# Another order of work on every engine in the second layer of a two-layer AdaLN model

## The diff under test

On VectorE, stage 4's scaling of the Wv product (`dx = mix_ps * rg`) moves ahead of the copy of kv, and its result (`xbs`, L1334) to right behind that copy. The low part of h (`hl`) moves from ahead of the second norm's statistics to behind that norm's `minus_mean`. The mix `xk` and the mix `xr` are taken apart, with `kd2` between them. On TensorE the exponentials' sum (`esum`) moves from ahead of the second turning of q and k to behind Wv; the wait of the o products for the statistics moves from the first bank to the second; the second norm's spread moves ahead of the products of q and k; and the wait of Wk for the receptance is taken bank by bank. On ScalarE `h3` moves ahead of the store of the result and the sigmoids of the keys. On GpSimd the second norm's `rstd` moves ahead of the next sample's presum.

```diff
             norm_presum(pool, ln3, i3, xbs[:, r, :, :])
+        if 3 in live:
+            norm_rstd(pool, ln3, i3, minus_half)
         if -1 in live:
...
             norm_presum(pool, ln0, ja, x)
-        if 3 in live:
-            norm_rstd(pool, ln3, i3, minus_half)
         if 2 in live:
...
             qk_sigmoid(i, r, range(KT))
+        if 3 in live:
+            act.wait_ge(ln3.s_add, i3 + 1)
+            wait_reuse(act, s["xk"], i3)
+            for k in range(KT):
+                modulated(cur3[:, :], h3[:, k, 1:T + 1], hx3, CB, SB, k).then_inc(s["h3"], 1)
         if 4 in live:
...
             act.copy(f2[:, :], flow_ps[0][:, 0:P]).then_inc(s["s2c"], 1)
-        if 3 in live:
-            act.wait_ge(ln3.s_add, i3 + 1)
...
         if 2 in live:
...
                       bc(pb[:, :].unsqueeze(1), [P, NS, KT]), ALU.mult).then_inc(s["gp"], 1)
+    def mixed(dst, mu, done):
+        for k in range(KT):
+            last = dve.scalar_tensor_tensor(out=dst[:, k, :], in0=dx[:, k, :], scalar=mu[:, k:k + 1],
+                                            in1=h3[:, k, 0:T], op0=ALU.mult, op1=ALU.add)
+        last.then_inc(s[done], 1)
     def turn(i, r, live):
...
             dve.tensor_tensor(fg[:, :, :], sas[:, r2, :, :], sis[:, r2, :, 0, :], ALU.mult).then_inc(s["fg"], 1)
+        if 4 in live:
+            dve.wait_ge(s["rg"], i4 * KT + KT)
+            for m in range(KT):
+                dve.wait_ge(s["v2"], i4 * KT + m + 1)
+                last = dve.tensor_tensor(dx[:, m, :], mix_ps[m][:, :], rg[:, m, :], ALU.mult)
+            last.then_inc(s["vr"], 1)
         if 2 in live:
...
                               bc(bd[:, :].unsqueeze(1), [P, KT, P]), ALU.mult).then_inc(s["kv"], 1)
-        if 0 in live:
-            dve.wait_ge(s["h0"], i * KT + KT)
-            dve.wait_ge(s["hh"], i * KT + KT)
-            dve.tensor_tensor(hl[:, :, :], h0[:, :, :], hh[:, :, :].bitcast(F32), ALU.subtract).then_inc(s["hl"], 1)
+        if 4 in live:
+            dve.wait_ge(s["vr"], i4 + 1)
+            dve.wait_ge(s["gb4"], i4 + 1)
+            for m in range(KT):
+                last = dve.scalar_tensor_tensor(out=xbs[:, r4, m, :], in0=dx[:, m, :], scalar=gb4[:, m:m + 1],
+                                                in1=xbs[:, r4, m, :], op0=ALU.mult, op1=ALU.add)
+            last.then_inc(s["y"], 1)
         if 3 in live:
...
                                      in1=bc(rs[:, :].unsqueeze(1), [P, TT, H]), op0=ALU.mult, op1=ALU.mult).then_inc(s["fo"], 1)
+        if 3 in live:
+            norm_minus_mean(dve, ln3, i3)
+        if 0 in live:
+            dve.wait_ge(s["h0"], i * KT + KT)
+            dve.wait_ge(s["hh"], i * KT + KT)
+            dve.tensor_tensor(hl[:, :, :], h0[:, :, :], hh[:, :, :].bitcast(F32), ALU.subtract).then_inc(s["hl"], 1)
         if -1 in live:
             norm_presum_squares(dve, ln0, ja)
-        if 3 in live:
-            norm_minus_mean(dve, ln3, i3)
         if 1 in live:
...
             dve.reciprocal(sis[:, r1, :, :, :].rearrange("p t a (g e) -> p t (a g) e", e=HG), by_head(flow_ps[1])).then_inc(s["si"], 1)
-        if 4 in live:
-            dve.wait_ge(s["rg"], i4 * KT + KT)
...
         if 3 in live:
...
                                   bc(fo[:, :, g * HG:(g + 1) * HG].unsqueeze(3), [P, TT, HG, HD]), ALU.mult).then_inc(s["ot"], 1)
+        if 3 in live:
+            dve.wait_ge(s["h3"], i3 * KT + KT)
+            dve.tensor_tensor(dx[:, :, :], h3[:, :, 1:T + 1], h3[:, :, 0:T], ALU.subtract).then_inc(s["dx"], 1)
+            dve.wait_ge(s["dx"], i3 + 1)
+            mixed(xr, mur, "xr")
         if 1 in live:
...
         if 3 in live:
-            dve.wait_ge(s["h3"], i3 * KT + KT)
-            dve.tensor_tensor(dx[:, :, :], h3[:, :, 1:T + 1], h3[:, :, 0:T], ALU.subtract).then_inc(s["dx"], 1)
...
+            mixed(xk, muk, "xk")
         if 3 in live:
...
         mm.then_inc(s[ready], 1)
-    def mix(i, name, xh, xl, ready):
+    def mix(i, name, xh, xl, ready, free=None):
         for m in range(KT):
+            if free is not None:
+                pe.wait_ge(s[free], i * KT + m + 1)
             for k in range(KT):
...
             norm_spread(pe, ln0, i, qkv_ps, ident)
+        if 1 in live:
+            turn_qk(i1, r1, range(KT, 2 * KT))
+        if 4 in live:
+            pe.wait_ge(s["k2l"], i4 + 1)
+            mix(i4, "Wv", kh, kl, "v2")
         if 2 in live:
...
             pe.matmul(out_ps[1][:, 0:H], ones, es[:, :], start=True, stop=True).then_inc(s["esum"], 1)
-        if 1 in live:
-            turn_qk(i1, r1, range(KT, 2 * KT))
...
         if 1 in live:
...
             pe.wait_ge(s["kv"], i2 + 1)
-            if 3 in live:
-                pe.wait_ge(ln3.s_mean, i3 + 1)
             for g in range(KT):
...
                     pe.wait_ge(s["rs"], i2 + 1)
+                    if 3 in live:
+                        pe.wait_ge(ln3.s_mean, i3 + 1)
                 for t in range(TT):
...
                 mm.then_inc(s["o_ps"], 1)
+        if 3 in live:
+            wait_reuse(pe, s["vr"], i3)
+            norm_spread(pe, ln3, i3, mix_ps, ident)
         if 0 in live:
...
             qk_products(i, range(KT))
-        if 3 in live:
-            wait_reuse(pe, s["vr"], i3)
-            norm_spread(pe, ln3, i3, mix_ps, ident)
         if 0 in live:
...
             pe.wait_ge(s["kl"], i3 + 1)
-            pe.wait_ge(s["rg"], i3 * KT + KT)
-            mix(i3, "Wk", kh, kl, "k_ps")
+            mix(i3, "Wk", kh, kl, "k_ps", "rg")
         if 2 in live:
...
```

More of the change, by code:

```diff
@@ L1208, in turn @@
                     act.copy(f2[:, :], flow_ps[0][:, 0:P]).then_inc(s["s2c"], 1)
-                if 3 in live:
-                    act.wait_ge(ln3.s_add, i3 + 1)
-                    wait_reuse(act, s["xk"], i3)
-                    for k in range(KT):
-                        modulated(cur3[:, :], h3[:, k, 1:T + 1], hx3, CB, SB, k).then_inc(s["h3"], 1)
                 if 2 in live:
@@ L1476, in turn @@
                     norm_spread(pe, ln0, i, qkv_ps, ident)
[L1477 to L1481, removed]
                 if 1 in live:
@@ L1487, in turn @@
                     mix(i4, "Wv", kh, kl, "v2")
+                if 2 in live:
+                    pe.wait_ge(s["es"], i2 + 1)
+                    wait_reuse(pe, s["attn"], i2 * KT)
+                    pe.matmul(out_ps[1][:, 0:H], ones, es[:, :], start=True, stop=True).then_inc(s["esum"], 1)
                 if 1 in live:
```

## The program it belongs to

```python
h = layernorm(x) * (1 + ca) + sa
q, k = sigmoid(h @ Wq + bq), sigmoid(h @ Wk_ + bk)      # 16 heads of 16 channels
v = h @ Wv_ + bv
sink_in  = 1 / sum((q + eps) * (sum_n(k) + eps))
src_out  = 1 / sum((k + eps) * (sum_n(q) + eps))
sink     = sum((q + eps) * (sum_n(k * src_out) + eps)) + eps
source   = clip(sum((k + eps) * (sum_n(q * sink_in) + eps)) + eps, -1, 1)
kv  = k.T @ (v * softmax_n(source) * 512)
o   = (q * sink_in) @ kv * sigmoid(sink)
x   = x + ga * (o @ proj + pb)
h   = layernorm(x) * (1 + cb) + sb
gap = h - h_of_the_token_before
xr, xk = h_of_the_token_before + mu_r * gap, h_of_the_token_before + mu_k * gap
x   = x + gb * sigmoid(xr @ Wr) * (relu(xk @ Wk) ** 2 @ Wv)
```

## Baseline

| what | value |
|---|---|
| time, median of 3 runs (lowest to highest) | 2350.55 us (2348.44 to 2352.83) |
| the profiled execution: its own time, and its span | 2348.38 us, 2346.6 us |
| busy, whole span: TensorE, VectorE, ScalarE, GpSimd | 91%, 61%, 45%, 28% |
| busy in 250 us of the second layer's loop (1990 to 2240): TensorE, VectorE, ScalarE, GpSimd | 234.70, 177.36, 148.89, 74.02 us |
| TensorE's granted clock in that stretch | 0.98 |
| start of the o products (L1519) in two turns that follow one another | 2080.93 and 2119.37 us |
| the exponentials' sum (L1481) in one turn, on TensorE | 0.37 us |
| the result of stage 4 (L1334), both halves, on VectorE | 1.55 us |

### Profiler output for the unedited kernel

One profiled execution on the slowest core, in us unless ns is written; L12 is line 12 of the kernel. 1 busy time (PEld: TensorE's weight loads), 2 busy tenths in 40 slices (PEclk: granted clock), 3 DMA queues, 4 the chain that ended last, 5 costly groups with the idle time before them and its releaser, 6 DMA issues. The chain is left out here.

```text
span 2346.6 us, 32103 instructions
## 1 busy us (share of the span) xinstructions
PE 2131.7 (91%) x11280; PEld 1728.4 (74%) x11280; DVE 1441.6 (61%) x2618; ACT 1060.9 (45%) x1686; POOL 648.5 (28%) x460
## 2 busy tenths in 40 slices
PE   4599999999999999999999999993789999999965
PEld 4478787877877787778778787782677787777754
DVE  1566676666666666666666666642467776777764
ACT  1444444444344444444444444422556666565622
POOL 0033233332332333323233333331122322232221
PEclk9799999999999999999999999996899999999987
DMA  2100000000000000000000000001001010101010
GB/s 108 56 10 10 10 19 11 10 19 11 10 10 10 20 10 10 20 10 9 11 10 19 11 10 19 1 10 61 28 24 50 28 56 28 54 27 54 19 37 18
DMA packets 16598, 55.31 MB, mean 24 GB/s; under 512 B 3232, under 2 KB 3744, under 8 KB 16160
## 3 DMA queue, kind: packets, MB, share of 16 engines
q10 hardware_dynamic: 11520, 41.95, 5.0%
q1 hardware_dynamic: 4896, 11.06, 1.4%
HBM read 36.23 MB, written 16.78 MB: 23 GB/s over the span
## 5 line engine op out<-in xcount | busy, mean ns | idle before, releaser
L458 POOL TENSOR_TENSOR a_silu<-a_silu,a_route_w_spread 128x512 f32<-128x512 f32 x128 | 171.8, 1342 | 601.5 <-ACT a_silu L388 601.5
L388 ACT ACTIVATE a_silu<-a_bank 128x512 f32<-128x512 f32 x256 | 152.7, 596 | 327.6 <-PE a_bank L849 302.1
L462 POOL TENSOR_TENSOR a_act_sum<-a_silu 128x512 f32<-128x512 f32 x128 | 176.0, 1375 | 235.7 <-DVE a_silu L710 235.7
L399 ACT CAST a_act_sum_hi<-a_act_sum 128x512 fp32r<-128x512 f32 x128 | 79.3, 619 | 281.7 <-POOL a_act_sum L462 280.0
L702 DVE TENSOR_TENSOR a_silu<-a_bank,a_silu 128x512 f32<-128x512 f32 x128 | 88.2, 689 | 126.0 <-PE a_bank L52 103.1
L716 DVE TENSOR_TENSOR a_act_sum_lo<-a_act_sum,a_act_sum_hi 128x512 fp32r<-128x512 f32 x128 | 87.8, 686 | 105.7 <-ACT a_act_sum_hi L399 105.7
L706 DVE TENSOR_TENSOR a_act_lo<-a_silu,a_act_hi 128x512 fp32r<-128x512 f32 x128 | 125.0, 977 | 42.6 <-ACT a_act_hi L392 42.6
L50 PE MATMUL a_bank<-a_h_hi,a_Wg_hi 128*128 128x512 f32 x256 | 113.0, 441 | 11.1 <-issue 11.1
L710 DVE TENSOR_TENSOR a_silu<-a_bank,a_silu 128x512 f32<-128x512 f32 x128 | 87.5, 684 | 43.3 <-PE a_bank L849 41.9
L847 PE MATMUL a_bank<-a_u_hi,a_B_hi 128*128 128x512 f32 x256 | 108.3, 423 | 0.4 <-ACT a_silu L388 0.4
L50 PE MATMUL a_bank<-a_h_hi,a_Wu_hi 128*128 128x512 f32 x256 | 103.0, 402 | 0.2 <-DVE a_silu L710 0.2
(11 more groups left out here) (328 smaller groups left out, 5999.8 us busy)
## 6 DMA issues: line engine op xcount, KB each, us to landing
a_x<-in_x ACTq DMA_DIRECT2D x16, 512.0 KB, 3.9
mid<-a_x ACTq DMA_DIRECT2D x16, 512.0 KB, 2.7
b_x<-mid ACTq DMA_DIRECT2D x16, 512.0 KB, 3.3
b_x_back<-mid ACTq DMA_DIRECT2D x16, 512.0 KB, 3.3
out<-b_x_back ACTq DMA_DIRECT2D x16, 512.0 KB, 2.7
m_w<-in_wmod SPq DMA_DIRECT2D x2, 1536.0 KB, 7.7
a_x<-in_Wc SPq DMA_DIRECT2D x1, 512.0 KB, 3.9
a_x<-in_Wg SPq DMA_DIRECT2D x1, 512.0 KB, 3.2
```

The costliest lines, as they stand in the source:

```text
L388: act.activation(sg[:, j, :], gate_ps[:, :], ACT.Silu).then_inc(s["silu"], 1)
L458: pool.tensor_tensor(sg[:, 1, :], sg[:, 1, :], rwbs[:, p, 1, :], ALU.mult).then_inc(s["sw"], 1)
L462: pool.tensor_tensor(cb[:, :], sg[:, 0, :], sg[:, 1, :], ALU.add).then_inc(s["comb"], 1)
```

## Expected

TensorE was taken to bound the second layer's loop, busy 234.70 of 250 us at 38.44 us a turn. Gains of 0.9 + 0.7 - 0.3 = 1.3 us a turn over 16 samples, about 20 us, gave 2330 us, between 2316 and 2342.

## Measured

The kernel now needs 0.76% less time.

The changed kernel takes 2331.69 us (median, 2330.76 to 2333.38) against 2351.69 us: a ratio of 0.9924, 95% interval 0.9904 to 0.9944, 20 us less. The profiled execution took 2330.76 us, its span is 2329.0 us. The table splits the two spans by the start of the reciprocal of the exponentials' sum on VectorE, which each sample has once (L1311 before, L1327 after).

The account below looks back on a forecast made before the run.

Parts of the forecast that it names:

- The wait for the norm's statistics: TensorE ahead of the o products, second layer's loop: 0.9 us a turn, claimed to go as the first bank needs no statistics.
- The wait of Wr: TensorE at Wr's weight loads: 0.7 us a turn, claimed to go because norm, spread and mix start about 2 us earlier.
- The waits for the exponentials' sum and at Wk: TensorE, 0.6 and 0.3 us a turn: claimed to become one wait at Wv, behind 9.8 us of ScalarE and VectorE work.
- 1.3 us a turn for 16 samples: Second layer's loop: total gain claimed as 0.9 + 0.7 - 0.3 us a turn, about 20 us, giving 2330 us.
- The sum: The forecast's addition of terms for the second layer's loop: 0.9 + 0.7 - 0.3 = 1.3 us a turn.
- The way to be slower: Spread ahead of q's products: late rstd holds TensorE, 2 us a turn, giving 2362 us; chance of slower overall 0.06.
- the four waits that the change aimed at: TensorE's waits a turn: norm's statistics 0.9, exponentials' sum 0.6, Wr 0.7, Wk 0.3 us; all gone would give 2311 us.

## Review

### Why the time was forecast rightly and the loop wrongly

The forecast was 2330 us, the kernel takes 2331.7 us, 20 us less than before. The size came out, but not from where it was put: that the number is right is luck.

The main cause, in two halves. First, the gain lies outside of the eleven middle turns of the second layer's loop (from the 3rd to the 14th of the 16 samples): of the 17.6 us between the two profiled executions these gave 0.1 us, the turn before them 4.5 us, the one behind them 1.8 us, and the run-out from the 15th sample on 8.5 us. Second, the middle turns gave nothing because a gain and a loss of 11 us cancel. TensorE's clock no longer falls in them (before, a turn at 1.2 GHz for a stretch took 40.0 us, one at full clock 38.4 us), and against it GpSimd's presum of the next sample, now right behind the second norm's rstd, holds VectorE up, so a turn at full clock takes 39.4 us. With the presum alone put one place later in the changed kernel, behind GpSimd's addition of the bias to x, a turn takes 37.4 us and the kernel 2309.3 us.

Point by point:

- *The wait for the norm's statistics, 0.9 us a turn, goes.* Right. What the forecast did not price is the clock: it took 38.44 us, a turn at full clock, for every turn, while six of the eleven took 40.0 us or more. With this wait put back in the changed kernel the clock of the loop fell from 1.00 to 0.97 and the time rose from 2331.7 to 2340.5 us; little of that rise lies in the loop, whose eleven middle turns took 435.6 instead of 433.7 us.
- *The wait of Wr, 0.7 us a turn, goes, since the norm, its spread and the mix all start 2 us earlier.* The wait went, but not for that reason, and it was mis-sized. The spread did start 1.9 us earlier against the o products (2.8 us behind their start instead of 4.6 us), but the low part for Wr ended 16.2 us behind it, against 16.3 us before: what the spread won was lost behind it on VectorE, where the presum of squares (2.38 us) now stands ahead of the norm's scaling. The wait is gone because TensorE reaches Wr 1.9 us later, 18.3 instead of 16.4 us behind the start of the o products. With the presum one place later the low part ends at 13.6 us. And the 0.7 us were idle time of the weight loads. In a turn at full clock before, TensorE ended the norm's sums at 2097.19 us and began Wr at 2097.33 us: 0.14 us.
- *The waits for the exponentials' sum and at Wk, 0.6 and 0.3 us, turn into one at Wv, since the way to Wv's low part on other engines stays as long.* Right. From the second receptance to the end of the low part for Wv ScalarE and VectorE took 9.8 us before (2100.44 to 2110.23 us) and 9.8 us after (2133.00 to 2142.80 us), and Wv now waits 1.0 to 1.2 us. With the sum and Wk's wait put back as they were in the changed kernel, it took 2333.6 us and a turn stayed at 39.3 us.
- *1.3 us a turn for 16 samples.* This step failed. At full clock a turn became 1.0 us longer. The sum held TensorE's waits and VectorE's order, with the durations of the old neighbours; it took it that what moves keeps its length. Minus-mean went from 0.16 to 1.22 us and the presum of squares from 0.69 to 2.38 us, and TensorE then waited 0.8 us at the spread and 0.9 us for the copy of the weighted sums. With the presum out of the way the turn is 1.0 us below the old one at full clock, near what was forecast.
- *The way to be slower: a late rstd holds the spread, at 2 us a turn.* The spread did wait, 0.8 us in a turn of the loop and 1.4 us in the run-out, but for minus-mean behind rstd, and not for rstd, which took 1.02 us before and after.

What decides is which two operations meet, and in which order. Minus-mean, the presum of squares and stage 4's result have two inputs in SBUF each, and where one of them began with an addition of GpSimd under way, it ended only behind that (stage 4's result took 2.39 us with stage 4's two operations alone put early in the kernel before, 2.33 us with the presum put back ahead of rstd in the changed kernel, and 1.4 us else). The reciprocal that reads PSUM took 0.95 us with the addition of the bias under way, in the kernel with the presum one place later, and 0.94 us alone in the changed kernel. The Trainium skill's page "SBUF — State Buffer", section "Summary: rules for kernel authors", says as a rule that where a VectorE operation has two SBUF inputs and the GpSimd operation reads SBUF, the second one to issue blocks fully until the first finishes. The trace agrees, with 1.22 us against 0.16 us. So putting the presum back ahead of rstd did not help either: the presum then met stage 4's result, and the kernel took 2332.6 us.

It is not always VectorE that waits, and not every pair counts. The second norm's presum on GpSimd has the same shape as the next sample's, which takes 1.27 us, but in both kernels it starts just behind VectorE's low part for Wv and takes 3.95 us, while VectorE's operations beside it, each with two SBUF inputs, keep their lengths (GpSimd's row and VectorE's three, after):

```profile
2141.74 3.96 POOL L89 TENSOR_TENSOR b_ln_xs<-b_x_back 128x512 f32<-128x512 f32 x1 [8.16 <-DVE b_x_back L1416]
```

```profile
2141.58 1.22 DVE L1286 TENSOR_TENSOR b_mix_k_lo<-b_mix_k,b_mix_k_hi 128x1024 fp32r<-128x1024 f32 x1
2142.71 1.22 DVE L1292 TENSOR_TENSOR b_v_tokens<-b_v_tokens,b_conserved_exp 128x1024 f32<-128x1024 f32 x1
2143.85 0.69 DVE L106 TENSOR_TENSOR b_ln_xs<-b_normed 128x512 f32<-128x512 f32 x1
```

And the factor of o took 0.23 us with GpSimd's rstd under way in the changed kernel, and no longer than elsewhere. No run here shows which of the two goes first where VectorE's operations follow each other without a gap.

The run-out was not in the sum by itself. Before, the scaling of the Wv product and stage 4's result stood in the chain between the second norm's statistics and its scaling; with these two put early and nothing else changed (a kernel of 2367.3 us, slower than before, since in its loop the next sample's presum met stage 4's result), the stretch from the 15th sample on lost 3.2 us, of 8.5 us with the whole change. In the chain that ended last, the way from the norm's rstd to Wr fell from 14.9 to 13.5 us and from 13.9 to 12.7 us in the last two turns. The rest of the 8.5 us was not taken apart; a part of it is clock, since the matmuls of the 15th sample's Wv stood 0.43 us apart at the end of that product before and 0.23 us after.

Open is what lowers the clock. In each kernel with a wait right ahead of the o products (0.87, 1.95 and 0.97 us) the clock fell there, in about every second turn or in every turn, and four kernels without it, the changed one among them, keep 1.00 in the loop. But the wait is not needed for a fall: with it filled with matmuls in the kernel before, the clock still fell in five of the eleven middle turns, twice in the o products and three times at Wr behind the first norm's sums, and the kernel took 2346.9 us.

### What to carry to other kernels

When an operation of VectorE or GpSimd is moved, its new neighbours on the other of the two engines belong into the sum: look for pairs that will run at the same time, with two SBUF inputs on VectorE, and place the one of GpSimd where VectorE reads PSUM or waits. A wait that is shortened on TensorE gains only as far as the next chain on other engines allows, here 9.8 us from the receptance to Wv; two of the four waits that the change aimed at moved there and gave nothing. A mean turn hides its parts: split the loop by turn and by granted clock before an unchanged mean is read as an unchanged loop.

### What the runs showed of the hardware that was not expected

- An operation of four elements a partition took 1.22 us instead of 0.16 us, because a GpSimd operation had begun 0.06 us earlier; one place later in GpSimd's list, it took 0.17 us and the kernel 22 us less.
- A GpSimd operation that started just behind one of VectorE's took 3.95 us instead of 1.27 us, while that one and the two VectorE operations right behind it kept their lengths: it can be GpSimd that pays.
- A wait of under 1 us in a turn of 38 us, with TensorE busy for 95% of it, was followed by some 3.4 us at 1.2 GHz in about every second turn, which cost 1.6 us each. A wait of 1.95 us at the same place came with such a stretch in every turn. With the wait filled the stretches stayed, in five of eleven turns.
